# Key-value products of linear attention: eight 128 by 128 products of summed keys in place of 128 products of 32 by 32

**Profile.** One profiled execution on the slowest core, in us unless ns is written; L12 is line 12 of the kernel. 1 busy time (PEld: TensorE's weight loads), 2 busy tenths in 40 slices (PEclk: granted clock), 3 DMA queues, 4 the chain that ended last, 5 costly groups with the idle time before them and its releaser, 6 DMA issues.

```text
span 1494.8 us, 23542 instructions
## 1 busy us (share of the span) xinstructions
PE 1233.8 (83%) x7724; PEld 627.4 (42%) x7724; DVE 995.0 (67%) x1607; ACT 879.0 (59%) x1457; POOL 468.7 (31%) x623
## 2 busy tenths in 40 slices
PE   5787799797978888787987879878897899979856
PEld 4333344344434344443544434444443444434343
DVE  2665587845778477766777567784677758684561
ACT  1656577564765657565675647746575666756412
POOL 2001016510464006530174203640056301641360
PEclk9887899998999999999999999999999999999977
DMA  7242223223242223332142232412234312420111
GB/s 249 48 108 69 66 63 79 76 57 100 57 114 61 51 74 83 87 85 76 37 97 73 73 100 57 111 41 66 81 69 102 85 43 75 94 59 2 43 28 43
DMA packets 51344, 111.31 MB, mean 74 GB/s; under 512 B 15504, under 2 KB 15760, under 8 KB 50992
## 3 DMA queue, kind: packets, MB, share of 16 engines
q1 hardware_dynamic: 48576, 100.85, 27.9%
q0 software_dynamic: 2480, 8.78, 1.9%
q10 hardware_dynamic: 192, 0.26, 0.1%
HBM read 21.75 MB, written 8.39 MB: 20 GB/s over the span
## 4 chain that ended last, share of the span: by engine, by line
PE 49%; DVE 22%; issue 14%; ACT 7%; SPq 4%; DMA 2%; POOL 1%; DVEq 0%; ACTq 0%; POOLq 0%
PE ps_o L585 11%; PE ps_s L570 11%; DVE negmax L937 10%; ACT probs L805 4%; PE work L716 4%; PE work L597 4%; PE work L721 4%; PE work L609 4%; PE work L658 3%; PE work L644 3%; DVE ln_st L1002 3%; DVE tok L1013 2%; SPq L417 2%; DVE t L1087 1%; ACT t L869 1%
## 5 line engine op out<-in xcount | busy, mean ns | idle before, releaser
L937 DVE TENSOR_REDUCE negmax<-ps_s 128x1 f32<-128x1024 f32 x512 | 620.4, 1216 | 328.7 <-PE ps_s L570 327.3
L805 ACT ACTIVATE probs<-ps_s,negmax 128x1024 f32<-128x1024 f32 x512 | 569.8, 1113 | 416.7 <-DVE negmax L937 412.7
L570 PE MATMUL ps_s<-q_st,k_st 128*128 128x512 f32 x1024 | 416.3, 493 | 148.1 <-ACT probs L805 98.8
L570 PEld LDWEIGHTS ps_s<-q_st,k_st 128*128 128x128 f32 x1024 | 172.5, 197 | 396.3 <-ACT probs L805 231.7
L585 PE MATMUL ps_o<-probs,v_scaled 128*32 128x512 f32 x2048 | 271.2, 651 | 6.0 <-POOL v_scaled L1213 6.0
L1213 POOL TENSOR_TENSOR v_scaled<-v_tok,rsums 128x128 f32<-128x128 f32 x128 | 51.6, 403 | 652.4 <-DVE rsums L943 651.3
L597 PE MATMUL work<-xg,w_qkv 128*128 128x512 f32 x256 | 121.3, 597 | 2.0 <-DVE t L1087 2.0
L585 PEld LDWEIGHTS ps_o<-probs,v_scaled 128*32 128x32 f32 x2048 | 56.8, 116 | 148.6 <-issue 135.2
L658 PE MATMUL work<-ln_ch,w_qk 128*128 128x512 f32 x232 | 110.8, 600 | 8.0 <-DVE k_ch L1113 8.0
L1272 POOL TENSOR_TENSOR x<-x,csum 128x1024 f32<-128x1024 f32 x45 | 106.5, 2368 | 3.2
L805 ACT ACTIVATION_READ_ACCUMULATOR probs<-ps_s,negmax 128x1 f32 x512 | 99.6, 194 | 0.0
(11 more groups left out here) (143 smaller groups left out, 1362.1 us busy)
## 6 DMA issues: line engine op xcount, KB each, us to landing
q_st<-hi SPq DMA_DIRECT2D x124, 128.0 KB, 2.4
q_st<-lo SPq DMA_DIRECT2D x124, 128.0 KB, 2.4
k_st<-hi SPq DMA_DIRECT2D x240, 64.0 KB, 2.0
k_st<-lo SPq DMA_DIRECT2D x240, 64.0 KB, 2.0
x<-in_x SPq DMA_DIRECT2D x8, 1024.0 KB, 4.9
out_x<-ln_ch SPq DMA_DIRECT2D x16, 512.0 KB, 3.5
xg<-in_x POOLq DMA_DIRECT2D x7, 1024.0 KB, 6.1
t<-shared SPq DMA_DIRECT2D x64, 64.0 KB, 2.3
```

What stands on the lines that cost most here:

```text
L570: mm = pe.matmul(ps_s[s % 2][:, half * HALF:half * HALF + HALF], k_st[:, h, j * P:j * P + P], q_st[g][:, h, half * HALF:half * HALF + HALF ...
L805: act.activation(probs[:, j % 2, h, :], ps_s[s % 2][:, :], ACT.Exp, bias=negmax[:, s % 4:s % 4 + 1], accum_out=sums[:, j % 2, h:h + 1]).th ...
L937: dve.tensor_reduce(negmax[:, s % 4:s % 4 + 1], ps_s[s % 2][:, :], AX_X, ALU.max, negate=True)\
```

**Timings so far.**

- time, median of 3 runs: 1504.45 us (1497.1 to 1507.12)
- the profiled execution: 1496.43 us, its span 1494.8 us
- TensorE matmul busy: 1233.8 us, 83%
- TensorE weight load busy: 627.4 us, 42%
- VectorE busy: 995.0 us, 67%
- ScalarE busy: 879.0 us, 59%
- GpSimd busy: 468.7 us, 31%
- products of line 674 (kv): 2048 of the 7724 matmuls recorded
- loads of the next image (xg) by GpSimd's queue: 7, of 1024 KB, median 6.1 us to landing

**Reference program.**

```python
def _rope(x):
    ...
    x1, x2 = (x[..., :d // 2], x[..., d // 2:])
    return x * cos + jnp.concatenate([-x2, x1], axis=-1) * sin

qk = x @ Wqk + bqk
q = jax.nn.elu(qk[..., :c]) + 1.0
k = jax.nn.elu(qk[..., c:]) + 1.0
q_r = _rope(qh).transpose(0, 2, 1, 3)
k_r = _rope(kh).transpose(0, 2, 1, 3)
kmean = kh.mean(axis=2)
z = 1.0 / (jnp.einsum('bhnd,bhd->bhn', qh, kmean) + 1e-06)
kv = jnp.einsum('bhnd,bhne->bhde', k_r * scale, vh * scale)
out = jnp.einsum('bhnd,bhde->bhne', q_r, kv) * z[..., None]
```

**Modification.** GpSimd adds the two rotated parts of the keys in place, half a group at a time, at slots given in its tables ("kadd": four in each image). VectorE's signal krot_done becomes krot_step, which GpSimd waits for; TensorE waits for GpSimd's krot_done. The key-value step of a group is then eight matmuls of 128 by 128 columns over the token blocks, with products across heads too, in place of 2 parts x 8 blocks x 4 heads = 128 of 32 by 32. VectorE's copy multiplies the full 128 by 128 result by the mask, where it spread a 128 by 32 result over the heads and multiplied by the same mask.

```diff
--- before.py
+++ after.py
@@ -89,7 +89,7 @@
 }
 
 POOL_POST = {
-    "rsqrt1": (11, 12, 13, 14), "rsqrt2": (38, 42, 44, 45), "kmean": (29,),
+    "kadd": (24, 27, 31, 32), "rsqrt1": (11, 12, 13, 14), "rsqrt2": (38, 42, 44, 45), "kmean": (29,),
     "lepe": (15, 16, 17, 20, 20, 21, 22, 23, 25, 25, 26, 28), "turn": (28, 30, 35, 36, 36, 37),
     "pairs": (44, 45, 46, 46),
 }
@@ -115,7 +115,7 @@
     "out": (41, 41, 43, 44), "uT": (41, 44, 44, 44), "fc2": (48,), "up": (56, 58), "lepe": (16, 23, 37),
 }
 POOL_TAIL = {
-    "rsqrt1": (3, 4, 10, 10), "rsqrt2": (45, 46, 48, 48), "kmean": (37,), "lepe": (10, 10, 12, 13, 20, 28),
+    "kadd": (23, 23, 39, 41), "rsqrt1": (3, 4, 10, 10), "rsqrt2": (45, 46, 48, 48), "kmean": (37,), "lepe": (10, 10, 12, 13, 20, 28),
     "turn": (38, 39, 40, 41, 41, 44), "pairs": (48, 48, 48, 49),
 }
 FOLD_AT = {"w1": (25, 27)}
@@ -329,6 +329,7 @@
         elu_done = sem("elu_done")
         ksum_done = sem("ksum_done")
         kmean_done = sem("kmean_done")
+        krot_step = sem("krot_step")
         krot_done = sem("krot_done")
         kvc_done = sem("kvc_done")
         qrot_done = sem("qrot_done")
@@ -371,7 +372,7 @@
             "proj": (x1_done, 4, lambda n: 1 + n), "x1T": (tok_done, 4, lambda n: 1 + n),
             "lnT": (ln_ch_done, 4, lambda n: 1 + n),
             "qk": (elu_done, 8, lambda n: 1 + n),
-            "kT": (krot_done, 4, lambda n: 1 + n), "kv": (kvc_done, 2, lambda n: 1 + n),
+            "kT": (krot_step, 4, lambda n: 1 + n), "kv": (kvc_done, 2, lambda n: 1 + n),
             "den": (den_copied, 1, lambda n: 1), "denT": (den_done, 1, lambda n: 1),
             "out": (attn_done, 4, lambda n: 1 + n), "uT": (t2_done, 4, lambda n: 1 + n),
             "ll": (ll_done, 1, lambda n: 1), "fc1": (gelu_done, 8, lambda n: 1 + n),
@@ -668,13 +669,9 @@
                 elif name == "kv":
 
                     pe.wait_ge(krot_done, 4 * b + 2 * n + 2)
-                    for r in range(2):
-                        for nb in range(NB):
-                            for h in range(HG):
-                                mm = pe.matmul(ps[D * h:D * h + D, 0:D],
-                                               rot_tok[:, r, nb, D * h:D * h + D],
-                                               tok[:, nb, P * n + D * h:P * n + D * h + D],
-                                               start=(r == 0 and nb == 0), stop=(r == 1 and nb == NB - 1))
+                    for nb in range(NB):
+                        mm = pe.matmul(ps[:, 0:P], rot_tok[:, 0, nb, :], tok[:, nb, P * n:P * n + P],
+                                       start=(nb == 0), stop=(nb == NB - 1))
                     mm.then_inc(made[name], 1)
                 elif name == "den":
                     pe.wait_ge(elu_done, 8 * b + 8)
@@ -1042,10 +1039,7 @@
                 elif name == "kv":
                     dve.wait_ge(made["kv"], 2 * b + n + 1)
 
-                    dve.tensor_tensor(kv_c[:, n, :].rearrange("p (h d) -> p h d", h=HG),
-                                      ps[:, 0:D].rearrange("p (o d) -> p o d", o=1).to_broadcast([P, HG, D]),
-                                      const("head_mask").rearrange("p (h d) -> p h d", h=HG), ALU.mult)\
-                       .then_inc(kvc_done, 1)
+                    dve.tensor_tensor(kv_c[:, n, :], ps[:, 0:P], const("head_mask"), ALU.mult).then_inc(kvc_done, 1)
                 elif name == "kT":
                     g, half = n // 2, n % 2
                     if g == 1:
@@ -1064,7 +1058,7 @@
                     for to, at in ((0, D // 2), (D // 2, 0)):
                         mu = dve.tensor_tensor(turned[:, :, :, to:to + D // 2], k_t[:, :, :, at:at + D // 2],
                                                angle("sin_tok", to, to + D // 2), ALU.mult)
-                    mu.then_inc(krot_done, 1)
+                    mu.then_inc(krot_step, 1)
                 elif name == "denT":
                     dve.wait_ge(made[name], b + 1)
                     heads = ps[:, :].rearrange("p (t k c) -> p t k c", t=4, k=2 * NG)[:, :, :, 0:HG]
@@ -1247,6 +1241,12 @@
                 pool.tensor_tensor(ln_rs[:, n, :], ln_var[:, n, :], const("minus_half")[:, 0:2], ALU.pow)\
                     .then_inc(done, 1)
 
+            def turned_keys(b, n):
+                rows = slice(4 * (n % 2), 4 * (n % 2) + 4)
+                pool.wait_ge(krot_step, 4 * b + n + 1)
+                pool.tensor_tensor(rot_tok[:, 0, rows, :], rot_tok[:, 0, rows, :], rot_tok[:, 1, rows, :], ALU.add)\
+                    .then_inc(krot_done, 1)
+
             def carry_wait():
 
                 pool.tensor_tensor(pool_carrier[:, :], const("eps")[:, 0:1], const("eps")[:, 0:1], ALU.add)
@@ -1300,6 +1300,8 @@
                         mean_keys(b)
                     elif name == "lepe":
                         lepe(kind, b, n)
+                    elif name == "kadd":
+                        turned_keys(b, n)
                     elif name == "turn":
                         turn_q(pool, b, n)
                     else:
```

**Predicted.** No single engine binds: TensorE, VectorE and ScalarE share a ring of two score banks in slots 28 to 34. Gains of 22 plus 3, minus 2, nothing for the epilogue, make 23 us: 1481 us, range 1464 to 1501.

**Effect.** Slower: a run takes 0.73% more time than it did.

The changed kernel took 1513.57 us (median of 9 runs, 1510.22 to 1519.55), the kernel before 1503.16 us beside it (median of 9, 1494.85 to 1508.64). The ratio is 1.0073, 95% interval 1.0045 to 1.0101: slower by 0.7%. The forecast was 1481 us, with a range of 1464 to 1501. The profiled execution's span is 1512.0 us, 17.2 us longer than before; the profiled execution of the kernel before was one of its faster ones (1496.43 us).

A forecast was written before the change was run, and what follows sets the result against it.

The forecast's parts named there:

- Nothing net for the tail: In the epilogue after the loop passes, the prediction counted no net gain or loss from the change.
- The price of the products: In each head group's key-value step, eight wide products were to take 1.05 us against 1.44 for 128 narrow ones.
- The 3 us forecast for shorter products: Key-value products: about 0.4 us saved each of 16 times, 6 us, perhaps half on the path, so 3 us.
- The stall behind the second set: TensorE's 3.5 to 4.05 us "issue" idle: instructions short behind a burst of 256 during the 1 MB load; should go or shrink.
- The 22 us that this was to give: Six loop passes, behind the second key-value set: 3.7 us gained in each, 22 us in all.
- let the products run 1 us: Second key-value set in a loop pass: products were to run from GpSimd's last sum at 794.8 to about 795.8.
- start the scores 2.2 us earlier: Behind the second set in a loop pass, next scores were to start at about 795.8 instead of 797.99.
- value products at the usual pace: Next value products after the idle in a loop pass: 1.9 us instead of 3.43 or so, a 1.5 us gain.
- The 2 us that the prediction took away for the last image: The last image loads no next image and goes on at once; only the later start is left, costing 2 us.
- The rival named in the prediction: Shortage tied to a place in the loop merely moves; GpSimd's 2 us wait stays 8 times, about 1515 us; no separate chance.
- the shortage: Behind the second set's burst, TensorE's instructions were said to run short while the 1 MB load moves, idling 3.5 to 4.05 us.
- the 23 us that the rewrite was meant to bring: Whole kernel: 22 us from six loop passes, plus 3 for shorter products, minus 2 for the last image, epilogue even.

**Why the prediction was wrong.**

The main cause of the measured outcome is GpSimd in the epilogue. With the change in the epilogue alone the kernel took 1.0069 of the time before, the same as with the whole change (1.0073); with the epilogue alone put back to the old products it took 0.9987 (0.9961 to 1.0013). The epilogue grew from 72.2 to 83.5 us. The third sum of the keys stands in GpSimd's order ahead of rotation steps that are ready, and waits 7.68 us for VectorE; with the third and fourth sum moved behind four rotation steps the epilogue took 76.5 us, so 7.0 of the 11.2 us are this order. Of the other 4.2 us, 3.9 go with the sums as such: without any (which leaves out the turned part of the keys) the epilogue took 72.5 us with the same wide products. Part of it is visible in the trace: the first two sums run ahead of the key means that TensorE waits for, and its wait grows from 4.80 to 6.77 us.

The forecast was 1481 us and the measured time 1513.57, 32.6 us more. About 11 us of the miss are the epilogue, and about 22 us are a gain in the body that didn't come.

**"Nothing net for the tail" failed.** The prediction took the epilogue to be even, without reading GpSimd's order there. Before the change GpSimd ran there through 12.7 us of rotation steps without a gap (1431.64 to 1444.36), next to the chain; a step put ahead of them that waits for the other engines' work holds all of them, and then the sum behind them that TensorE needs. It was +11.2 us.

**The price of the products had the wrong sign.** The prediction set 1.05 us for eight wide products against 1.44 us for 128 narrow ones. Each product stands in the profile as two records; it is 64 narrow ones in 1.44 us against eight wide ones in 2.02 us at the full clock. The 3 us forecast for shorter products don't exist. Each image has two sets of products, one for each group of heads. At the first of them it cost little, though: in the fourth loop pass the next scores started 2.14 us after the narrow products began, 0.70 us of it a wait for ScalarE, and in the changed kernel 2.07 us after the wide ones.

**The stall behind the second set was read rightly.** The prediction held that TensorE's idle of 3.5 to 4.05 us, put to "issue", came from a burst of instructions meeting the load of the next image. In all six loop passes before the change, a block of 16,384 bytes of the instruction queue started 2.4 to 2.8 us after the burst began, as the load ended, and the scores started 1.3 to 1.5 us after the block had moved. The idle vanished in all six loop passes with the wide products, stayed in all six where the body was left as before (3.56 to 3.71 us), and vanished with the narrow products too when the load was issued seven slots earlier. That one number brought 1482.19 against 1500.61 us.

**The 22 us that this was to give were not kept.** The prediction put the second set 2 us later for GpSimd's sums, and that was right (2.08 to 2.14 us of waiting in each loop pass). It then let the products run 1 us and start the scores 2.2 us earlier than before. But the wait comes close behind another of 1.30 us, and the granted clock is low behind it. These are windows of one loop pass of the changed kernel, the wait and then the products (columns: window, its length, busy us and records of TensorE, its weight loads, VectorE, ScalarE and GpSimd, then the granted clock, DMA share and GB/s):

```profile
971.00:974.70 3.70, 0.73 (x2) 0.30 (x2) 3.25 (x5) 2.45 (x5) 3.70 (x4) 1.00 0.90 322
974.80:978.00 3.20, 3.20 (x17) 3.20 (x17) 1.29 (x2) 1.16 (x3) 3.12 (x3) 0.54 0.63 142
```

At 0.54 of full speed the products took 3.50 us; over the six passes they took 2.45 to 3.75 us in place of the assumed 1. (The clock isn't low each time: with the same body and the same wait, the kernel with two of the epilogue's sums put later took 2.02 us for them in its first pass.) Wait and slow products together fill most of the gap that the stall had left: the scores start 0.4 us earlier on average, not 2.2.

The prediction also counted 1.5 us a pass for value products at the usual pace, as part of the stall. What had made them slow was the clock: before the change it was 0.54 behind the stall (798.70 us on, where they took 3.43 us). After it they took 1.92 to 2.72 us, 1.1 us less on average. So between the exponentials of slot 34 and those of slot 38 a pass gained 1.4 us. By slot 40 only 0.7 us of it were left, and over the whole pass 0.2 us (the six passes took 1051.5 us before and 1050.2 after). Half of what went is at a place where the clock is low again: the next value products took 2.54 to 2.88 us in three of the six passes, where they took 1.92 or 1.93 before the change in all six. These are windows of the fourth pass, one of the three, over the first value products and over the next, before the change and then after:

```profile
798.70:802.00 3.30, 3.30 (x17) 0.56 (x16) 2.02 (x3) 1.68 (x3) 0.37 (x1) 0.54 0.00 0
808.00:811.00 3.00, 3.00 (x23) 1.19 (x22) 2.17 (x4) 1.88 (x3) 0.52 (x3) 1.00 0.00 0
```

```profile
799.00:802.40 3.40, 3.40 (x21) 0.94 (x19) 2.02 (x3) 0.99 (x1) 3.40 (x2) 0.71 0.02 2
808.00:811.00 3.00, 3.00 (x17) 2.10 (x19) 2.56 (x5) 1.22 (x3) 0.00 (x0) 0.50 0.00 0
```

Where the rest went is not shown; the passes of one kernel differ by more than that.

Without the sums the scores start 3.3 us earlier in the fourth pass, no product of the second set is slowed, and the kernel took 1482.21 us. So a gain was there, and GpSimd's path took it. That this time is close to the forecast of 1481 is luck: the forecast had GpSimd's sums in it, and even without them the six passes gave 13.4 us (they took 1038.1), not 22. With the old products and the load issued earlier they gave 17.9 us (1033.6). The 2 us that the prediction took away for the last image were 2.6 us (157.5 us from its first exponentials to its last, 154.9 before).

**The rival named in the prediction** (the shortage moves elsewhere, only GpSimd's delay stays, 1515 us) came near the measured time by luck: the shortage did not move, the delays in the body and what the vanished stall gave cancelled out, and the loss is in the epilogue, which the rival doesn't name.

**What to carry to other kernels.**

A step moved to an engine with spare time is paid for by its place in that engine's order: look in every phase, the epilogue too, at what stands behind it and at what the step itself waits for. Before pricing by a row, divide its records by the products that the code makes. When an idle put to "issue" follows a burst of small instructions, look at which large transfer moves at that time; to move the transfer may be a change of one number, and here it brought 18 of the 23 us that the rewrite was meant to bring. A gain at one place of a pass is not yet a gain of the pass: compare whole passes too.

**What the runs showed of the hardware.**

A burst of 128 matmul records with their weight loads in 1.4 us is followed by 3.52 to 4.05 us of idle on TensorE that the profile puts to "issue", if a 1 MB load is under way, and by no such idle if it isn't. These are windows of the kernel before over the burst and the idle, then one over the same burst with the load issued seven slots earlier; the last two numbers are the DMA share and GB/s:

```profile
792.80:794.30 1.50, 1.46 (x129) 1.30 (x128) 1.50 (x2) 0.94 (x1) 1.50 (x1) 1.00 1.02 401
794.30:798.00 3.70, 0.01 (x1) 0.19 (x2) 1.44 (x3) 1.87 (x5) 3.62 (x3) 1.00 0.80 203
783.60:785.10 1.50, 1.48 (x129) 1.31 (x128) 1.50 (x2) 0.94 (x1) 1.42 (x2) 1.00 0.54 127
```

The instruction queue moved 77 packets before and 63 after:

```profile
q8 instruction: 77, 1.26, 0.4%
q8 instruction: 63, 1.03, 0.3%
```

The change takes 1792 matmul records away and as many weight loads, 3584 records for 14 packets fewer. That makes some 256 records a packet, an estimate, as a packet more or less may fall inside the span. By it one set of narrow products, 128 records of each kind, uses up a whole packet in 1.4 us.

The Trainium skill, page "Runtime: NRT & Kernel Launch", section "Instruction fetch mechanics", says that a sequencer fetches its instructions in blocks of 16 KiB through a DMA queue of its own. The trace agrees: each packet has 16,384 bytes. The same section holds that fetching is mostly hidden; in the six loop passes here it wasn't.

The DMA records of the trace show the late block itself. In the pass of the first two windows the burst begins at 792.82, the load of the next image lands at 796.06, a packet of the instruction queue starts at 795.30 and ends at 796.60, and the scores start at 797.99. In all six passes the packet starts 2.4 to 2.8 us after the burst and 0.04 to 0.8 us before the load's landing, and the scores start 1.3 to 1.5 us after the packet's end, 2.3 to 2.7 us after the end of the exponentials that they also wait for; behind the first sets, with no load under way, they follow those by 0.14 us. With the load issued earlier the packet starts 0.5 to 0.6 us after the burst in each of the six, and the scores start 0.2 to 0.5 us after those exponentials. So the packet came some 2 us later while the load was moving. With the wide products and no sums no packet moves between the second set's start and the scores behind it.

TensorE's granted clock was 1.00 through a stretch with 0.73 us of matmuls in 3.70 us, and 0.54 in the 3.2 us of full work right behind it: mostly at the lower of its levels of 1.2 and 2.4 GHz. In the epilogue both sets of wide products ran wholly at the lower level, 3.78 and 3.75 us against 2.02 at the full clock, as these windows of the changed kernel show:

```profile
1441.00:1445.00 4.00, 4.00 (x19) 3.36 (x16) 0.00 (x0) 0.59 (x1) 0.58 (x1) 0.50 0.00 0
1455.80:1459.40 3.60, 3.60 (x17) 3.60 (x18) 0.00 (x0) 0.00 (x0) 3.60 (x2) 0.50 0.00 0
```

GpSimd's sum of 128x512 took 1.27 us, near the 1.2 us that was forecast; the two of the epilogue's first group, which ran while VectorE worked on other buffers, took 3.49 us together instead of 2.5, and one VectorE operation beside one of GpSimd's took 3.25 us where it took 1.28 us in the kernel before. Which of the two engines held the other can't be read from the records.
